# Attention on one core: the score blocks for the row maxima as one matmul with 128 stationary columns instead of four with 32

## What was changed

A block for the maxima is one matmul whose stationary operand is all 128 queries of the block. It writes all 128 partitions of the same PSUM buffer, with the same 97 rows of contraction and the same 512 moving columns. Nothing else is changed.

```diff
                     rows = ROW_MASK + 1
-                    for c in range(0, P, HD):
-                        mm = pe.matmul(max_ps[c:c + HD, use % RING, :],
-                                       qst(u % NSLOT)[0:rows, hd, qt * P + c:qt * P + c + HD],
-                                       kst[u // NQ % 2][0:rows, hd, kc * CH:(kc + 1) * CH], start=True, stop=True)
-                    mm.then_inc(max_scores, 1)
+                    pe.matmul(max_ps[:, use % RING, :], qst(u % NSLOT)[0:rows, hd, qt * P:(qt + 1) * P],
+                              kst[u // NQ % 2][0:rows, hd, kc * CH:(kc + 1) * CH], start=True, stop=True)\
+                      .then_inc(max_scores, 1)
```

## What the kernel has to compute

```python
h = _ada_norm(x, cond, ln1_g, ln1_b, ada1_w, ada1_b)
q, k, v = _split_heads(h @ wq + bq), _split_heads(h @ wk + bk), _split_heads(h @ wv + bv)
q, k = _apply_rotary(q, sin, cos), _apply_rotary(k, sin, cos)
scores = jnp.einsum('bhqd,bhkd->bhqk', q, k) / np.sqrt(HD)
scores = jnp.where(attn_mask[:, None, None, :], scores, -jnp.inf)
attn = jax.nn.softmax(scores, axis=-1)
out = jnp.einsum('bhqk,bhkd->bhqd', attn, v)
x = residual + out.transpose(0, 2, 1, 3).reshape(x.shape) @ wo + bo
h = _ada_norm(x, cond, ln2_g, ln2_b, ada2_w, ada2_b)
return x + jax.nn.gelu(h @ ff_w1 + ff_b1, approximate=False) @ ff_w2 + ff_b2
```

## Where the time went without the edit

| what | value |
|---|---|
| time before, median of two runs | 2703.85 us (2703.16 to 2704.53) |
| the profiled execution's own time | 2706.07 us |
| its span, first to last instruction | 2704.0 us |
| mean granted TensorE clock | 0.989 of full speed |
| TensorE (PE) busy over the span | 2619.9 us, 97% |
| PE busy from 600 to 1200 us, inside attention | 599.94 of 600 us |
| ScalarE, VectorE, GpSimd busy in the same 600 us | 511.05, 512.99, 554.32 us |
| granted clock in the same 600 us | 1.00 |

### Profiler output for the unedited kernel

How to read it: one execution, slowest core, us unless ns; L and a number is a source line. 1 busy time by engine, 2 the same in 40 slices (tenths; PEclk the granted TensorE clock), 3 DMA queues, 4 the chain that set the end, 5 groups by cost and what they waited for, 6 DMA issues and landing times. The chain is left out here.

```text
span 2704.0 us, 63968 instructions
## 1 busy us (share of the span) xinstructions
PE 2619.9 (97%) x27050; PEld 1185.7 (44%) x27050; DVE 1844.5 (68%) x3080; ACT 1633.4 (60%) x2593; POOL 1747.7 (65%) x896
## 2 busy tenths in 40 slices
PE   5999789999999999999999999999899999999999
PEld 4444335444444444444444444444244444444444
DVE  6778688888888888888888888888642342334231
ACT  2334308888888888888888888888732123213312
POOL 1666538999999999999999999999722120211110
PEclk9999889999999999999999999999999999999999
DMA  6566420111101101111101111010022111201110
GB/s 230 184 187 192 125 88 28 44 30 36 38 28 44 38 28 38 36 36 38 36 30 36 36 38 40 26 55 14 13 56 62 56 23 47 63 19 56 51 32 16
DMA packets 150650, 153.66 MB, mean 57 GB/s; under 512 B 53550, under 2 KB 115374, under 8 KB 149334
## 3 DMA queue, kind: packets, MB, share of 16 engines
q1 hardware_dynamic: 149496, 148.71, 18.1%
q10 hardware_dynamic: 868, 0.86, 0.1%
HBM read 99.16 MB, written 42.76 MB: 52 GB/s over the span
## 5 line engine op out<-in xcount | busy, mean ns | idle before, releaser
L1343 ACT ACTIVATE probs<-st_ps,sc 128x512 f32<-128x512 f32 x2048 | 1268.9, 687 | 248.6 <-PE st_ps L1533 241.8
L1370 DVE TENSOR_REDUCE block_max<-max_ps 128x1 f32<-128x512 f32 x1984 | 1254.4, 685 | 214.0 <-PE max_ps L1463 206.4
L1260 POOL TENSOR_TENSOR psum<-probs 128x1024 f32<-128x1024 f32 x450 | 1063.2, 2392 | 131.4 <-PE l_ps L1561 127.6
L1765 PE MATMUL y_ps<-w,gh 128*128 128x512 f16 x1536 | 332.8, 379 | 0.0
L1846 ACT ACTIVATE gf<-u_ps,b,sc 128x512 f32<-128x512 f32 x128 | 99.5, 777 | 359.3 <-PE u_ps L1755 328.6
L1272 POOL TENSOR_TENSOR psum<-psum,probs 128x1024 f32<-128x1024 f32 x124 | 291.9, 2393 | 0.0
L1823 DVE SCALAR_TENSOR_TENSOR gh<-gf,sc,gh 128x512 f16<-128x512 f32 x128 | 105.6, 830 | 251.0 <-ACT gh L1865 251.0
L1548 PE MATMUL o_ps<-probs,vst 128*32 128x512 f32 x2064 | 269.5, 592 | 0.0
L1548 PE MATMUL o_ps<-probs,values_or_outputs 128*32 128x512 f32 x2048 | 268.6, 592 | 0.0
L1561 PE MATMUL l_ps<-psum,ones 128*32 128x512 f32 x1816 | 237.7, 592 | 3.1 <-POOL psum L1260 3.1
L1765 PEld LDWEIGHTS y_ps<-w,gh 128*128 128x128 f16 x1536 | 150.3, 98 | 181.2
(11 more groups left out here) (163 smaller groups left out, 2794.0 us busy)
## 6 DMA issues: line engine op xcount, KB each, us to landing
keys_or_tokens<-in_L_cond_ff_w SPq DMA_DIRECT2D x16, 1024.0 KB, 8.2
inv_sum<-inverses SPq DMA_DIRECT2D x132, 64.0 KB, 2.0
v<-vt SPq DMA_DIRECT2D x8, 1024.0 KB, 5.8
keys_or_tokens<-in_x SPq DMA_DIRECT2D x8, 1024.0 KB, 8.4
out<-keys_or_tokens SPq DMA_DIRECT2D x7, 1024.0 KB, 4.2
o_hi<-ohl SPq DMA_DIRECT2D x33, 128.0 KB, 1.9
o_lo<-ohl SPq DMA_DIRECT2D x33, 128.0 KB, 1.9
adaw<-in_L_cond_ada_w SPq DMA_DIRECT2D x2, 2048.0 KB, 12.5
```

Of the source, the lines that this page charges most:

```text
L1260: pool.tensor_tensor(psum2[:, slot_of(unit, u, j), heads, :], probs[:, k % NSLOT, heads, :], probs[:, (k + 1) % NSLOT, heads, :], ALU.add) ...
L1343: act.activation(probs[:, kt % NSLOT, hd, :], st_ps[:, n % RING, :], ACT.Exp, scale=keep["sc"][:, C_ALPHA:C_ALPHA + 1]).then_inc(probs_rea ...
L1370: dve.reduce_max(block_max[:, par, j // NQ, j % NQ:j % NQ + 1], max_ps[:, slot, :], AX.X).then_inc(max_used, 1)
L1765: mm = pe.matmul(y_ps[:, t % 2, :], gh[:, gp, m, t * P:(t + 1) * P], keep["w2"][:, wp, m, :], start=n == 0 and m == 0, stop=n == 2 and m = ...
```

## Timing with the edit

New time over old: 1.159, so slower.

The time goes from 2703.85 us to 3135.28 us (3132.95 to 3137.62), slower by 431.4 us; the ratio is 1.159, 95% interval 1.1571 to 1.1609. The forecast was 3091 us.

What follows compares the result with a forecast made beforehand. TensorE was taken to bound attention; 1984 maxima blocks at 0.195 us per pair of shape changes add 387 us, and 2704 + 387 = 3091 us, range 3040 to 3150 us.

Steps and rivals of the forecast that it cites:

- TensorE bounds attention: Attention stage: TensorE busy 599.94 of 600 us, so any cost per maxima block moves the end directly, 1984 times.
- Streaming is equal: Blocks for the maxima: one 128-column matmul takes 0.217 us, four 32-column ones start 0.22 us apart; nothing gained or lost.
- The price of a pair of changes: Maxima blocks between 32-column sets: about 0.10 us entering, 0.09 leaving, near 0.195 together; 1984 times gives 387 us.
- The strongest rival: Output projection: the 0.19 us are its own, so time stays about 2700 us; within 2% had chance 0.06.

## Review

### Why the prediction was right in its mechanism and 44 us too low

**The cause.** TensorE pays for a change between sets of matmuls with 32 stationary columns and a matmul with 128. The one matmul with 128 columns streams as long as the four side by side, but it stands between sets with 32 columns, so each block brings one change in and one out. That costs 0.217 us per block, 13.92 us per unit of 64 blocks, and 31 units of it are the 431 us measured. With the same instructions, but the blocks for the maxima put two by two so that half of the changes vanish, the kernel took 2923.3 us, about half of the loss; with the scores given 128 columns too, so that changes remain only around products and sums, it took 2873.97 us.

**TensorE bounds attention, so all of the price reaches the end: right.** From 600 to 1200 us it was busy 600 of 600 us after, and 599.94 before. The other engines' shares fell and gave nothing back.

**Streaming is equal, 0.217 us either way, and the fewer instructions are worth nothing: right.** With scores and maxima both at 128 columns, one starts 0.21 to 0.22 us after the other, as four-matmul sets do among themselves. 5952 matmuls and their weight loads went away without a gain that can be seen: in the kernel before, a set's weights were loaded 0.22 us ahead of its matmuls, while the set before ran.

**The price of a pair of changes, one in and one out, put at 0.195 us: too small, and the term that was mis-sized.** It came from a single place of the last unit of the kernel before, where the output projection's matmuls with 128 columns stand between sets with 32, by starts printed to 0.01 us: 0.32 - 0.22 on entering, 0.96 - 0.87 on leaving. Measured over 30 units of the kernel after it is 0.217 us a block. 1984 times 0.022 us are the 44 us that the forecast was short. Part of the error is the single place and its rounding: of the twelve such steps of the projection in that unit, the nine that come behind scores average 0.203 us, which would have given 3107 us. Another part is not paid at the changes: after the change the scores behind products and sums start 0.88 us after them instead of 0.86, though both have 32 columns, and 23 of these in a unit make some 15 us in all. What remains is a difference between places, as the runs gave 0.209 to 0.234 us a pair depending on which shapes and operands met. Why the scores behind the products come later, and why the pairs differ, is open.

**The strongest rival, that the 0.19 us belong to the projection's own operands and waits: wrong.** With the scores alone given 128 columns, so with other operands and another consumer, the kernel took 3120.08 us. In its last unit the same projection stands between scores of its own shape:

```profile
2306.68 0.39 PE L1532 MATMUL st_ps<-queries,kst 99*128 99x512 f16 x1
2306.91 1.03 PE L1504 MATMUL max_ps<-wo,values_or_outputs 128*128 128x512 f16 x4
2307.77 0.60 PE L1532 MATMUL st_ps<-queries,kst 99*128 99x512 f16 x2
```

There it starts 0.23 us after the scores and they follow it after 0.86 us, where it was 0.32 and 0.96 us between sets with 32 columns. Its operands are the same and the price is gone.

**What the trace can mislead to.** After the change TensorE's weight loads for the maxima seem to wait 351.1 us for VectorE between 600 and 1800 us. But VectorE itself waited 361.4 us for TensorE in that stretch, and with the scores at 128 columns too the same wait was 11.8 us, with VectorE's work unchanged. So VectorE, which the profile names as the releaser, was not what held TensorE up; the gap is the engine's own.

**What lies inside the price.** After the change the weight load at each change of shape starts together with its own matmul, not ahead of it as before. With the scores at 128 columns too, the loads between blocks of that shape run ahead again: scores that start at 1001.72 us were loaded from 1001.50 us. The Trainium skill says, on the page "TensorEngine Tiling (Array Packing)", section "Tiling Modes", that changing the tiling mode, not just the tile, drains TensorE. The trace agrees that each such change has a price, about 0.11 us in either direction. The Trainium skill's page "TensorE: Matmul & The Clock Gate", section "LDWEIGHTS (loading the stationary operand)", has the load's time grow with the number of its columns. Neither the recorded loads nor the price follow that here: after the change a load has a median of 93 ns for 32 columns and 96 for 128, with two matmuls of 64 columns it has 106, and a pair of changes costs 0.234 us against 64 columns, 0.217 against 128. Whether the 0.11 us are a drain or the time of a load that can't run ahead was not told apart: both would show the same starts, and a load's recorded time is nearly the price of one change.

### What to carry to other kernels

Count the changes of stationary shape in the order of TensorE's instructions, not the instructions: where TensorE is full, each change between 32 and 128 columns cost about 0.11 us here, half of what a matmul with 512 moving columns takes. Four matmuls with 32 columns side by side were no loss, and joining them within a stream of such sets was dear; if shapes must mix, group the matmuls of one shape. A lone matmul with 16 columns counted here with those of 128. Such a price can be read before the change where the old trace already holds a matmul of the other shape between its neighbours. Read it from all such places, since 0.01 us counts when it is paid 2000 times, and leave a margin: here even nine places would have been 28 us short.

### What the runs showed of the hardware that was not expected

Two matmuls with 64 columns between sets with 32 cost more than one with 128: 0.234 against 0.217 us per block, 3167.4 against 3135.28 us in all. With the scores and maxima at 128 columns, leaving the float32 products cost more than entering them: 1.00 - 0.87 = 0.13 us against 0.31 - 0.22 = 0.09 us.

Another number of columns alone does not bring the price. The transpose of the maxima has only 16 stationary columns. Here it is in the kernel before, between sets with 32 columns, and then with scores and maxima at 128 columns:

```profile
1841.19 0.39 PE L1533 MATMUL st_ps<-queries_or_h,kst 99*32 99x512 f16 x4
1841.52 0.28 PE L1471 MATMUL max_ps<-ident,row_max 128*16 128x128 f32 x1
1841.72 0.40 PE L1463 MATMUL max_ps<-kst,queries 97*32 97x512 f16 x4
```
```profile
501.45 0.38 PE L1530 MATMUL st_ps<-queries_or_h,keys_or_tokens 99*128 99x512 f16 x1
501.67 0.27 PE L1469 MATMUL max_ps<-ident,row_max 128*16 128x128 f32 x1
501.78 0.38 PE L1462 MATMUL max_ps<-keys_or_tokens,queries 97*128 97x512 f16 x1
```

Between the 128 it starts 0.22 us after the scores, as any block there does, and the next block follows after 0.11 us; between the 32 the two steps are 0.33 and 0.20 us, together 0.20 us more, one pair of changes. So a lone matmul with 16 columns went with those of 128 and not with the sets of 32. Why is open. The rows of contraction made no such difference: sets with 97 and with 99 rows follow each other after 0.22 us, in the kernel before with 32 columns and here with 128.
